# Two fc1 chunks inside the last attention units, their raw copies, and a reordered odd unit in a transformer block on one core

### What does this kernel compute?

```python
ada = silu(t_emb) @ w_ada + b_ada
shift_a, scale_a, gate_a, shift_f, scale_f, gate_f = jnp.split(ada, 6, axis=-1)
x = x + gate_a[:, None, :] * _attn(_modulate(_ln(x), shift_a, scale_a), w_qkv, b_qkv, w_proj, b_proj)
h = _modulate(_ln(x), shift_f, scale_f)
h = gelu(h @ w_fc1 + b_fc1, approximate=True) @ w_fc2 + b_fc2
return x + gate_f[:, None, :] * h
```

### What does the change do?

In units 12 and 13, PE computes fc1 chunks 0 and 1 of the first MLP group into bank 5, and ScalarE copies them raw to `hg`; their gelu follows in unit 15, in place. Chunks 2, 3 and 4 move into unit 14 (banks 5, 6 and half of 1), and chunks 0 and 1 of the second MLP group stand after unit 15, where chunks 2 and 3 of the first stood. ScalarE does three gelus before the last result copy. In odd units PE turns the new group and turns back the previous result ahead of `turn_result`. GpSimd does `left_parts` of an odd unit's group in the even unit before it, ahead of the residual, and in units 2 and 3 `alt_parts` ahead of the weight sums. Many waits on PE that others imply are left out. The diff, cut to its core:

```diff
         def hidden_bank(g, c):
 
-            return bank((5, 6, 2, 3, 5)[c] if g == 0 else 2 + c % 4)
+            if g == 0:
+                return (bank(5), bank(5), bank(5), bank(6), bank(1)[:, GT:2 * GT])[c]
+            return bank(2 + c % 4)
+        def early_chunk(u):
+            return u - (B - 4) if B - 4 <= u < B - 2 else None
 
...
             for u in range(0, LAST_UNIT + 1):
                 if u in (0, 2, 4):
                     rstd(3 + u // 2)
-                G = turn_group(u)
-                if G is not None:
-                    if G == 3:
-                        pool.wait_ge(bl_in, 16)
-                    left_parts(G)
+                if u == 1:
+                    pool.wait_ge(bl_in, 16)
+                    left_parts(3)
                 if k_group(u) is not None:
                     mask_keys(k_group(u))
+                if u >= 2 and turn_group(u + 1) is not None:
+                    left_parts(turn_group(u + 1))
+                if u == B - 2:
+                    left_parts(GROUPS + 2)
+                if 2 <= u < 4 and is_batch(u):
+                    alt_parts(u)
                 if u < 4:
                     weight_adds(4 + u)
-                if u == B - 2:
-                    left_parts(GROUPS + 2)
                 if is_batch(u - 2):
                     residual(u - 2)
                 if u in (8, 10, 12):
                     rstd2((u - 8) // 2)
-                if is_batch(u) and u < B - 1:
+                if (u < 2 or u >= 4) and u < B - 1:
                     alt_parts(u)
...
+            def gelu(g, c):
+                m = HCH[c][1]
+                src = hg[0:m, 0, c, :] if g == 0 and c < 2 else hidden_bank(g, c)[0:m, 0:GT]
+                act.wait_ge(f1_done, NCH * g + c + 1)
+                if g >= 2:
+                    act.wait_ge(f2_done, GB * (g - 1))
+                nc.scalar.activation(hg[0:m, g % 2, c, :], src, ACT.Gelu_apprx_tanh).then_inc(g_ready, 1)
...
                     exponents(u + 1)
+                if u == B - 1:
+                    act.wait_ge(raw_copied, 2)
+                    for c in range(3):
+                        gelu(0, c)
                 if is_batch(u):
...
+                if early_chunk(u) is not None:
+                    c = early_chunk(u)
+                    act.wait_ge(f1_done, c + 1)
+                    nc.scalar.activation(hg[:, 0, c, :], hidden_bank(0, c)[:, 0:GT], ACT.Copy).then_inc(raw_copied, 1)
...
             for g in range(GROUPS):
-                for c, (_, m) in enumerate(HCH):
-                    act.wait_ge(f1_done, NCH * g + c + 1)
-                    if g >= 2:
-                        act.wait_ge(f2_done, GB * (g - 1))
-                    nc.scalar.activation(hg[0:m, g % 2, c, :], hidden_bank(g, c)[0:m, 0:GT], ACT.Gelu_apprx_tanh)\
-                        .then_inc(g_ready, 1)
-                    if g == 1 and c == 0:
+                for c in range(NCH):
+                    if (g, c) > (0, 2):
+                        gelu(g, c)
+                    if g == 1 and c == 1:
                         attended_copy(B - 1)
-                    if c == 2 and g + 2 < GROUPS:
+                    if c == (2 if g > 0 else NCH - 1) and g + 2 < GROUPS:
                         modulate(GROUPS + g + 2, bank(0))
...
             for u in range(0, LAST_UNIT + 1):
                 if is_batch(u + 2):
                     b = u + 2
-                    if u < 2:
-                        pe.wait_ge(km1_ready, 1)
-                    else:
-                        pe.wait_ge(km_ready, b // GB - 1)
-                    pe.wait_ge(both_copied, b // GB)
-                    if b // GB == 1:
-                        pe.wait_ge(fourth_keys, 2)
-                    else:
-                        pe.wait_ge(fourth_in, 5 * 16 * (b // GB - 1))
-                    pe.wait_ge(q_copied, b // GB)
-                    pe.wait_ge(max_ready, 3 * b)
-                    if k_group(u - 1) is not None:
-                        pe.wait_ge(k_copied, k_group(u - 1) - 1)
+                    if b % GB == 0:
+                        pe.wait_ge(q_copied, b // GB)
+                        if b // GB == 1:
+                            pe.wait_ge(km1_ready, 1)
+                            pe.wait_ge(both_copied, 1)
+                            pe.wait_ge(fourth_keys, 2)
+                        else:
+                            pe.wait_ge(km_ready, b // GB - 1)
+                            pe.wait_ge(fourth_in, 5 * 16 * (b // GB - 1))
+                    elif k_group(u - 1) is not None:
                         pe.wait_ge(both_copied, k_group(u - 1))
-                    if is_batch(u - 1):
+                    if early_chunk(u - 1) is not None:
+                        pe.wait_ge(raw_copied, early_chunk(u - 1) + 1)
+                    elif q_group(u - 1) is None and k_group(u - 1) is None and is_batch(u - 1):
                         pe.wait_ge(ot_copied, u)
-                    if is_batch(u - 3):
-                        pe.wait_ge(pr_ready, u - 2)
...
                 if u == B - 2:
 
-                    pe.wait_ge(wh_in, 16)
-                    pe.wait_ge(wl_ready, 4)
-                    pe.wait_ge(ht_ready, GB * (GROUPS + 1))
-                    pe.wait_ge(hl_ready, GROUPS)
+                    pe.wait_ge(raw_copied, 2)
                     pe.wait_ge(max_ready, 3 * B)
                     pe.wait_ge(qa_ready, B)
-                    hidden(0, 0)
+                    hidden(0, 2)
                 if is_batch(u + 1):
                     b = u + 1
-                    pe.wait_ge(qa_ready, b + 1)
-                    pe.wait_ge(ex_ready, 2 * b)
+                    if u >= B - 2:
+                        pe.wait_ge(qa_ready, b + 1)
+                    if u < 2:
+                        pe.wait_ge(ex_ready, 2 * b)
                     pe.wait_ge(v_copied, b)
                     if is_batch(u - 2):
                         pe.wait_ge(att_copied, 2 * (u - 1))
                     if turn_group(u - 1) is not None:
                         pe.wait_ge(ht_ready, GB * (turn_group(u - 1) + 1))
                         pe.wait_ge(hl_ready, turn_group(u - 1))
-                    if is_batch(u - 1):
-                        pe.wait_ge(at_ready, u)
                     scores_k(b)
...
+                        pe.wait_ge(v_copied, u + 1)
                     after_maxima(u, 1)
                     values(u)
                 if k_group(u) is not None:
                     g = k_group(u)
-                    pe.wait_ge(ht_ready, GB * (g + 1))
-                    pe.wait_ge(hl_ready, g)
+                    if u == 0:
+                        pe.wait_ge(ht_ready, GB * (g + 1))
+                        pe.wait_ge(hl_ready, g)
                     after_maxima(u, 2)
-                    pe.wait_ge(q_copied, g - 1)
                     chunk(g, C_K, bank(5)[:, 0:GT], k_done)
                     chunk(g, C_B, bank(5)[:, GT:2 * GT], b_done)
                 if q_group(u) is not None:
                     g = q_group(u)
                     after_maxima(u, 2)
-                    pe.wait_ge(k_copied, g - 1)
-                    pe.wait_ge(both_copied, g)
                     chunk(g, C_Q, bank(5)[:, 0:GT], q_done)
+                if early_chunk(u) is not None:
+                    if early_chunk(u) == 0:
+                        pe.wait_ge(wh_in, 16)
+                        pe.wait_ge(wl_ready, 4)
+                        pe.wait_ge(ht_ready, GB * (GROUPS + 1))
+                        pe.wait_ge(hl_ready, GROUPS)
+                    after_maxima(u, 2)
+                    hidden(0, early_chunk(u))
...
-                    pe.wait_ge(att_copied, 2 * (u - 1))
+                    if u > B - 2:
+                        pe.wait_ge(att_copied, 2 * (u - 1))
+                        pe.wait_ge(pr_ready, u - 2)
+                def turned_back():
+                    pe.wait_ge(alt_ready, 2 * u)
+                    after_exponents(u, 1)
+                    if u > B - 2:
+                        pe.wait_ge(att_copied, 2 * (u - 1))
+                    turn_back(u - 1)
+                if is_batch(u - 2):
                     after_maxima(u, 3)
-                    if u >= 3:
-                        pe.wait_ge(pr_ready, u - 2)
                     project(u - 2)
                 if is_batch(u + 2):
-                    pe.wait_ge(max_ready, 3 * (u + 3))
+                    after_maxima(u, 3)
                     turn_maxima(u + 2)
+                if turn_group(u) is not None:
+                    after_exponents(u, 2)
+                    turn(turn_group(u), bank(1)[:, 0:GT], bank(2)[0:LROWS, GT:GT + GT // 2].bitcast(BF16))
+                    if is_batch(u - 1):
+                        turned_back()
+                if u == B - 2:
+                    hidden(0, 3)
                 if is_batch(u) and u < B - 1:
                     pe.wait_ge(ot_copied, u + 1)
-                    after_exponents(u, 2)
                     turn_result(u, bank(3))
```

(42 more changed lines are left out.)

### What does the profiler show before the change?

The page is one execution under the profiler, slowest core; times in us unless marked ns, Lnnn a source line. Parts: engine busy times, 40 slices in busy tenths (PEclk is TensorE's granted clock), DMA queues, the critical chain, the costliest instruction groups (busy, mean ns, idle before and its releaser), DMA issues.

```text
span 159.2 us, 5102 instructions
## 1 busy us (share of the span) xinstructions
PE 147.6 (93%) x1941; PEld 116.6 (73%) x1941; DVE 98.0 (62%) x288; ACT 91.3 (57%) x213; POOL 82.7 (52%) x236
## 2 busy tenths in 40 slices
PE   7987899999979999999999998898999999999992
PEld 2665665888758778777777776675789788889882
DVE  6598996888777758778878778732524325321003
ACT  3177948587769477458448546558634623642340
POOL 7117732806856970951962953673475774662110
PEclk9999999999999999999999999999999999999998
DMA  3891620109230147100100100000001011101111
GB/s 74 240 266 40 187 88 4 26 25 244 69 82 7 27 121 178 29 5 0 32 0 4 30 0 4 2 4 0 4 0 37 7 32 43 37 0 37 41 37 37
DMA packets 11833, 8.37 MB, mean 53 GB/s; under 512 B 1097, under 2 KB 11138, under 8 KB 11810
## 3 DMA queue, kind: packets, MB, share of 16 engines
q1 hardware_dynamic: 11810, 8.05, 18.7%
HBM read 6.23 MB, written 1.20 MB: 47 GB/s over the span
## 4 chain that ended last, share of the span: by engine, by line
PE 71%; POOL 9%; DVE 9%; ACT 5%; issue 3%; POOLq 0%; ACTq 0%; DVEq 0%
PE upper L1177 12%; PE upper L884 8%; PE lower L875 7%; PE lower L935 6%; PE upper L865 5%; PE upper L856 5%; PE upper L935 5%; PE upper L825 3%; PE lower L912 2%; PE upper L891 2%; DVE nm L696 2%; PE lower L901 2%; POOL km L364 2%; PE lower L936 2%; PE lower L848 1%
## 5 line engine op out<-in xcount | busy, mean ns | idle before, releaser
L491 ACT ACTIVATE ex<-lower 128x1024 f32<-128x1024 f32 x32 | 31.0, 1021 | 24.1 <-PE lower L875 24.1
L696 DVE TENSOR_REDUCE nm<-upper 128x4 f32<-128x512 f32 x32 | 20.6, 685 | 8.8 <-PE upper L868 8.8
L1177 PE MATMUL upper<-w,hg 128*128 128x144 f32 (+2 forms) x160 | 21.3, 286 | 0.4 <-ACT hg L592 0.4
L1177 PEld LDWEIGHTS upper<-w,hg 128*128 128x128 f32 (+2 forms) x160 | 20.2, 189 | 1.2 <-ACT hg L592 0.6
L592 ACT ACTIVATE hg<-lower 128x256 f32<-128x256 f32 (+1 forms) x23 | 8.8, 384 | 20.0 <-PE lower L936 19.8
L702 DVE TENSOR_REDUCE nm<-upper 128x8 f32<-128x1024 f32 x16 | 19.4, 1215 | 0.0
L884 PE MATMUL upper<-ex,vp 128*32 128x128 f32 x512 | 17.3, 275 | 0.3 <-DVE nm L696 0.3
L364 POOL TENSOR_TENSOR km<-kt,few 128x768 f32<-128x768 f32 x6 | 8.8, 1471 | 16.4 <-ACT kt L513 16.4
L865 PE MATMUL upper<-km,qt 32*128 32x384 f32 x128 | 14.8, 531 | 1.3 <-issue 1.0
L884 PEld LDWEIGHTS upper<-ex,vp 128*32 128x32 f32 x512 | 13.1, 109 | 2.5 <-issue 0.8
L480 ACT ACTIVATE ht<-lower,mod 128x128 f32<-128x128 f32 x32 | 12.9, 454 | 3.4 <-PE lower L851 2.8
(11 more groups left out here) (159 smaller groups left out, 333.5 us busy)
## 6 DMA issues: line engine op xcount, KB each, us to landing
gates<-gate_d SPq DMA_DIRECT2D x1, 1152.0 KB, 8.0
out_x<-yo SPq DMA_DIRECT2D x7, 144.0 KB, 1.9
gates<-gate_d SPq DMA_DIRECT2D x1, 864.0 KB, 6.2
xs<-in_x SPq DMA_DIRECT2D x4, 144.0 KB, 2.9
xs<-in_x SPq DMA_DIRECT2D x2, 288.0 KB, 5.7
bl<-left_d SPq DMA_DIRECT2D x1, 512.0 KB, 4.8
qt<-kt SPq DMA_DIRECT2D x6, 64.0 KB
k<-kt SPq DMA_DIRECT2D x24, 9.0 KB
```

Source lines behind the costliest of these rows:

```text
L491: nc.scalar.activation(ex[:, b % 2, 2 * i:2 * i + 2, :], lower[:, 2 * i:2 * i + 2, :], ACT.Exp, scale=SCALE).then_inc(ex_ready, 1)
L696: nc.vector.tensor_reduce(nm[:, r, TILE * j + MROW:TILE * j + MROW + 4], bank(4 + j).rearrange("p (h m) -> p h m", h=4), AX.X, ALU.max, ne ...
L1177: mm = nc.tensor.matmul(bank(6 + b)[:, 0:D], hg[0:n, g % 2, c, b * N:(b + 1) * N], w2[0:n, c, :], start=(c == 0), stop=(c == NCH - 1))
```

### How fast was the old version?

| what | us |
|---|---|
| median of three runs (lowest, highest) | 161.66 (161.49, 161.81) |
| the profiled execution's own time | 161.24 |
| its span in the profile | 159.2 |
| PE busy | 147.6 (93%) |
| VectorE, ScalarE, GpSimd busy | 98.0, 91.3, 82.7 |

### Did it help?

The edit saved 1.5% of the run time.

| | before | after |
|---|---|---|
| median, us (lowest to highest) | 161.66 (161.34 to 161.81, 5 runs) | 159.13 (159.05 to 161.51, 5 runs) |
| ratio after / before, with its 95% interval | | 0.9851 (0.9833 to 0.9868) |

The change is 2.5 us faster. In part of its executions TensorE runs a stretch of the MLP at its lower clock, which takes some 2 us more; the ratio leaves those out, and the highest time of the table and the profile that came with the result are such ones. So the change is read here from a second profile, of the same kernel on another chip, at full clock: execution 159.17 us, span 157.0 us against 159.2 before, first scores of the first sequence at 10.60 us against 10.63.

The account below looks back on a forecast made before the run. The prediction took PE, busy 93% of the span, to bound the kernel. It summed 0.8 - 0.6 + 0.1 = 0.3 us faster, with shorter waits perhaps adding a little: likeliest 161.3 us, range 160.3 to 162.1.

Parts of the forecast that it names:

- the shorter lists of waits on TensorE: Across the kernel, TensorE's shorter list of waits may give a little; no size was put in the sum.
- Unit 3's wait for GpSimd's parts: In unit 3, parts and alt made ahead of the weight sum remove PE's 0.81 us wait: 0.8 us won.
- Units 9 and 11: GpSimd's block now ends with alt, and PE's turn-back and turn-result come behind that wait: 0.3 us lost in each.
- The way to slower: Odd units push scores and copies back 0.45 us each in units 5 to 13, or last result 0.5 us later: 162.2 us.
- The filled gaps: Units 12 to 14: some 2 us less PE work before the second MLP group, but a stall there leaves about 0.1 us.
- the last sequence's chain: Second scores to result copy, now behind three gelus, is not shortened; its result was expected about 0.2 us later.

### Why was the prediction wrong?

The main cause of the 2.5 us is the part that the prediction set at "a little" and left out of its sum: the shorter lists of waits on TensorE. This is the step that failed. Alone they made the kernel before 0.8 us faster (160.89 us, ratio 0.995). Put back into the changed kernel, the long lists cost 1.3 us by the first scores of the last sequence and left the whole level with the kernel before (161.93 us; at full clock 160.57 to 162.08 us).

Where the time goes is seen at the first scores of the odd units, before which TensorE waits for ScalarE's copy out of bank 5 and for VectorE's `qa`, the queries for the second scores. In the long list the wait for the copy stood second of six entries. In unit 9 the entries behind it, all satisfied, started 0.11 us apart, and the weights were loaded 0.43 us after the copy's end and 0.34 us after that of `qa`; with the short list it was 0.20 and 0.12 us. Over the five odd units from 3 to 11 the time behind `qa` is 1.88 us before and 0.60 us in the change. With the old list put back at the first scores alone it was 1.71 us again. Seven satisfied waits that the built program put ahead of the late one cost nothing: there it was 0.50 us. The sign was in the trace before, though not among the rows that the prediction chose: the idle ahead of these loads stands there as "issue", that is, no producer is named for it, and it recurs in every second unit.

The other terms of the sum, at full clock, where the traces show 2.2 us in all. They overlap with the gain of the lists and with one another, so they do not add up exactly:

- Unit 3's wait for GpSimd's parts, 0.8 us won: right. The changed kernel gains 0.76 us over that unit, and with the two orders alone the kernel was 0.93 us ahead by its end. Here the parts of the change help each other: with the short lists alone this wait grew to 1.09 us and took back some of their gain.
- Units 9 and 11, 0.3 us lost in each because GpSimd's block of work now ends with `alt`: right in kind, too small. 0.46 and 0.45 us were lost, since TensorE came to the turn-back earlier and then waited for GpSimd, 1.7 us in the two (0.84 us in unit 9). With the orders alone units 9 to 12 took back 0.81 us of 0.95, and the whole time did not change (ratio 1.000).
- The other odd units, left out of the sum: units 7 and 13 gain 0.41 and 0.33 us in the changed kernel. In unit 7 the turn and turn-back now fill the 0.21 us in which TensorE's weight load waited for the result copy. Unit 5 gains 0.31 us in the trace shown and nothing in three other traces of the same work, two of which wait at its end for a transfer of the keys. The way to slower that the prediction named, all odd units 0.45 us longer, did not come; its 162.2 us does not follow from that either, as five units at 0.45 us give about 163 us by the prediction's own terms.
- The filled gaps, of which the prediction left 0.1 us because TensorE would then stall for GpSimd's parts: the mechanism was right and the size nearly. Chunks alone won 0.26 us by the second MLP group (ratio 1.001 in the whole), as TensorE then stands 1.50 us at that group's turn. In the changed kernel the parts come 1.94 us earlier than before (117.26 against 119.20 us), and TensorE, which waits for them, can be no further ahead there. A smaller step failed here: the last sequence's chain was to end 0.2 us later. With the chunks alone the parts ended at 119.13 us, no later than before. In the changed kernel the last result is turned at 110.90 us against 112.83, 0.4 us more than the lead of 1.5 us with which its first scores start. With those parts made ahead of the last sequence's own work the stall went and the time fell to 157.67 us (ratio 0.977), 1.5 us below the change at full clock: this is where the chunks' gain lies.

With the lists at 1.3 us instead of "a little", the forecast of 161.3 us would have been about 160; the odd units and the last chain make up most of the rest. The traces account for 2.2 of the 2.5 us, and on a second chip the two kernels, run side by side, were 2.2 us apart at full clock (161.35 against 159.0 to 159.2 us), so the remainder is of the size of the scatter between sets of executions.

### What carries over to other kernels?

On an engine that bounds the kernel, look at idle that the profile puts to "issue" ahead of instructions with long lists of waits, and that recurs in every turn of a loop: dropping waits that others imply is then a change of its own, worth a run before any reordering. What counts is what stands behind the late wait, and the built program, not the source, gives that order. And filling gaps on the bounding engine pays only as far as the next producer is early: name the first instruction behind the filled gaps that needs another engine, and pull its producer forward in the same change.

### What did the runs show of the hardware?

A stall of 1.5 us on TensorE can cost more than itself. In the changed kernel with the long lists, the windows behind the stall (busy us of each engine in stretches of 2 us, then the granted clock, DMA share, GB/s):

```profile
116.00:118.00 2.00, 1.27 (x8) 0.65 (x6) 1.05 (x4) 0.83 (x3) 1.11 (x4) 1.00 0.00 0
118.00:120.00 2.00, 1.03 (x8) 0.86 (x9) 0.29 (x1) 0.68 (x2) 1.66 (x5) 0.99 0.00 0
120.00:122.00 2.00, 2.00 (x9) 1.64 (x8) 0.98 (x5) 0.77 (x3) 1.03 (x3) 0.50 0.24 74
122.00:124.00 2.00, 2.00 (x13) 2.00 (x12) 0.93 (x3) 0.00 (x0) 1.19 (x4) 0.66 0.00 0
```

After a stretch in which TensorE was busy 2.3 of 4 us, the granted clock is 0.50, the lower of its two levels (1.2 of 2.4 GHz), for the next 2 us and part of those after. The Trainium skill, "TensorE: Matmul & The Clock Gate", section "What's actually happening", names these two levels and an idle engine as the condition of the lower; the row agrees on the level. With the same stall, and TensorE busy 2.3 of the 4 us around it, the profile of the changed kernel at full clock stays at 1.00 there, so the stall alone does not decide it. But the lower clock came with no kernel that lacks the stall: the mean granted clock was 0.989 in 22 of 48 executions of the five kernels whose traces have it, and 0.997 or more in all 75 of the four that have not. What decides it within a kernel stays open.

The Trainium skill, "Perfetto Trace Analysis", section "Identifying Dependency Chains", says that an instruction with waits on several engines may get wait instructions put before it; the trace agrees, with 250 of them on TensorE before and 117 after for the same 1941 matmuls. What they cost depends on where they stand: in unit 9 those behind the late wait started 0.11 us apart, though satisfied, and the weight load came 0.34 us after its last producer instead of 0.12 us.
